# Two expert layers: indirect row writes replaced by a list of slots, row gathers by it, and a plain read at the end

### What is the reference?

```python
# first expert layer (ln_g, ln_b, W1, W2 per expert; top 2 of 8)
xn = (xt - mu) * rsqrt(var + LN_EPS)
xe = xn[None, :, :] * ln_g[:, None, :] + ln_b[:, None, :]
h = gelu(einsum('end,edh->enh', xe, W1) + b1[:, None, :], approximate=False)
y = einsum('enh,ehd->end', h, W2) + b2[:, None, :]
sel = take_along_axis(transpose(y, (1, 0, 2)), top_idx[:, :, None], axis=1)
out = (weights[:, :, None] * sel).sum(axis=1)
...
# second expert layer (top 2 of 4)
for ei in range(NUM_EXPERTS):
    g = where(topk_i == ei, w, 0.0).sum(-1)
    hh = gelu(x @ W1[ei] + b1[ei], approximate=False)
    out = out + g[..., None] * (hh @ W2[ei] + b2[ei])
```

### What was edited?

`clear_tables` goes. `place_tokens` writes no rows; the rows are saved in node order (`save_rows`), and `list_slots` inverts the places: one-hot matrices of each place's low 7 bits and its high bits are multiplied on TensorE into the list of which node each slot asks for (`asker`) and, in the second layer, the row its answer goes to (`answer`), with rows of its own for empty slots. In both layers GpSimd gathers each chunk's rows by this list into six buffers. In the first layer (`fed_experts`) the scatters of 256 columns stand between the gathers, unrolled, eight columns to a chunk; answers and mix stay as before, and 200 columns are left to `sum_cells`. In the second (`listed_experts`, whose TensorE, ScalarE and VectorE parts are those of the first but for the number of waits on the stores) GpSimd scatters the answers to the rows of their node and choice, and `mix_rows` reads them with ten plain transfers, mixes, and stores the output in pieces.

```diff
 @phase
-def clear_tables(g, tag, tables):
...
@@ -2070,6 +2044,7 @@
         ch.step(dve.tensor_tensor(total[:, :, :], total[:, :, :], by_expert, ALU.mult))
         ch.step(dve.tensor_reduce(place_f[:, :], total[:, :, :].rearrange("p n j -> p j n"), AX, ALU.add))
         dve.tensor_copy(places[:, :], place_f[:, :]).then_inc(placed, 1)
+        dve.wait_ge(placed, 1)
...
+
+    if slots is None:
+        return
 
...
-def routed_experts(g, tag, slots, made, owners, w1, b1, w2, b2, ln_g, ln_b):
+def list_slots(g, tag, places, asker, answer):
...
+    turns, cols = places.shape[1], asker.shape[1]
+    pieces = 5
+    step = turns // pieces
+    trash = turns * P
...
+    def _(dve):
+        ch = Chain(dve, chain)
+        ch.inc(dve.tensor_scalar(low_i[:, :], places[:, :], P - 1, None, ALU.bitwise_and))
+        ch.step(dve.tensor_scalar(high_i[:, :], places[:, :], 7, None, ALU.logical_shift_right))
+        ch.inc(dve.tensor_copy(low[:, :], low_i[:, :]))
+        ch.inc(dve.tensor_copy(high[:, :], high_i[:, :]))
+        dve.wait_ge(lane_done, 1)
+        ch.step(dve.tensor_copy(lane[:, :], p_lane))
+        ch.step(dve.tensor_scalar(after_lane[:, :], lane[:, :], float(trash + P), None, ALU.add))
+        shape = [P, turns, cols]
+        ch.step(dve.tensor_tensor(high_hot[:, :, :], high[:, :].unsqueeze(2).to_broadcast(shape),
+                                  g.count_bf[:, 0:cols].unsqueeze(1).to_broadcast(shape), ALU.is_equal))
+        dve.tensor_scalar(marked[:, :, 0, :], high_hot[:, :, :], lane[:, 0:1], None, ALU.mult).then_inc(marked_ready, 1)
+        dve.tensor_tensor(marked[:, :, 1, :], high_hot[:, :, :],
+                          g.count_bf[:, 1:turns + 1].unsqueeze(2).to_broadcast(shape), ALU.mult).then_inc(
+                              marked_ready, 1)
+        for k in range(pieces):
+            some = slice(k * step, (k + 1) * step)
+            wide = [P, step, P]
+            dve.tensor_tensor(low_hot[:, some, :], low[:, some].unsqueeze(2).to_broadcast(wide),
+                              g.count_bf[:, 0:P].unsqueeze(1).to_broadcast(wide), ALU.is_equal).then_inc(low_ready, 1)
+        dve.wait_ge(listed, 1)
+        ch.step(dve.tensor_copy(turn_of[:, :], p_list[:, cols:2 * cols]))
+        ch.inc(dve.scalar_tensor_tensor(out=row_of[:, :], in0=turn_of[:, :], scalar=float(P), in1=p_list[:, 0:cols],
+                                        op0=ALU.mult, op1=ALU.add))
+        ch.inc(dve.tensor_scalar(second[:, :], turn_of[:, :], float(g.tiles + 1), float(-g.tiles * P), ALU.is_ge,
+                                 ALU.mult))
+        ch.step(dve.scalar_tensor_tensor(out=empty[:, :], in0=turn_of[:, :], scalar=0.0, in1=trash_row[:, :],
+                                         op0=ALU.is_equal, op1=ALU.mult))
+        ch.inc(dve.scalar_tensor_tensor(out=second[:, :], in0=row_of[:, :], scalar=float(-P), in1=second[:, :],
+                                        op0=ALU.add, op1=ALU.add))
+        if answer is not None:
+            ch.inc(dve.scalar_tensor_tensor(out=answer[:, :], in0=row_of[:, :], scalar=float(-P), in1=empty[:, :],
+                                            op0=ALU.add, op1=ALU.add))
+        ch.wait()
+        ch.step(dve.tensor_scalar(asker[:, :], second[:, :], 0.0, None, ALU.max))
+
+    @block.tensor
+    def _(pe):
+        pe.matmul(p_lane, g.before_bf[:, :], g.ones_bf[:, 0:1], start=True, stop=True).then_inc(lane_done, 1)
+        pe.wait_ge(marked_ready, 2)
+        for j in range(turns):
+            if j % step == 0:
+                pe.wait_ge(low_ready, j // step + 1)
+            mm = pe.matmul(p_list[:, 0:2 * cols], low_hot[:, j, :], marked[:, j, :, :].rearrange("p k c -> p (k c)"),
+                           start=j == 0, stop=j == turns - 1)
+        mm.then_inc(listed, 1)
+
+
+@phase
+def save_rows(g, tag, y, table, ready=None):
+
+    step = 5
+    saved = g.sem(f"{tag}_saved")
+    block = g.block
+    @block.sync
+    def _(sp):
+        for t in range(0, g.tiles, step):
+            if ready is not None:
+                sp.wait_ge(ready, t + step)
+            sp.dma_start(table[t * P:(t + step) * P, :].rearrange("(t p) d -> p t d", p=P),
+                         y[:, t:t + step, :]).then_inc(saved, 16)
+        sp.wait_ge(saved, 16 * (g.tiles // step))
+
+
...
+def fed_experts(g, tag, table, made, asker, owners, w1, b1, w2, b2, ln_g, ln_b, beside):
...
-    rows = sb("rows", [P, 2, subs, dim])
+    held = 6
+    rows = sb("rows", [P, held, subs, dim])
+    at = ctx.enter_context(nc.sbuf_tensor(f"{tag}_at", [P, SLOTS], I32))
+    what = ctx.enter_context(nc.sbuf_tensor(f"{tag}_what", [P, SLOTS], I32))
...
-            if c >= 2:
-                sp.wait_ge(s["turned"], c - 1)
-            sp.dma_start(rows[:, c % 2, :, :], slots[c * CHUNK:(c + 1) * CHUNK, :].rearrange(
-                "(j p) d -> p j d", p=P)).then_inc(rows_in[c % 2], 16)
...
 
+    @block.gpsimd
+    def _(pool):
+        def fetch(c):
+            if c >= held:
+                pool.wait_ge(s["turned"], c - held + 1)
+            for j in range(subs):
+                of = c * subs + j
+                pool.indirect_dma_start(
+                    out=rows[:, c % held, j, :], out_offset=None, in_=table,
+                    in_offset=bass.IndirectOffsetOnAxis(ap=asker[:, of:of + 1], axis=0)).then_inc(rows_in[c % held], 16)
+
+        def scatter(n, words, place, to, since):
+            for h in range(2):
+                half = slice(h * HALF, (h + 1) * HALF)
+                if n:
+                    for b in range(h * HALF, (h + 1) * HALF):
+                        pool.wait_ge(scattered[b], n * 16)
+                now = slice(since + h * HALF, since + (h + 1) * HALF)
+                pool.tensor_copy(at[:, half].bitcast(U16), place[:, now].bitcast(U16)).then_inc(staged, 1)
+                pool.tensor_copy(what[:, half].bitcast(U16), words[:, now].bitcast(U16)).then_inc(staged, 1)
+                pool.wait_ge(staged, n * 4 + h * 2 + 2)
+                for b in range(h * HALF, (h + 1) * HALF):
+                    pool.indirect_dma_start(
+                        out=to, out_offset=bass.IndirectOffsetOnAxis(ap=at[:, b:b + 1], axis=0),
+                        in_=what[:, b:b + 1], in_offset=None).then_inc(scattered[b], 16)
+
+        for c in range(held):
+            fetch(c)
+        n = 0
+        for words, place, to, since, until in beside:
+            for first in range(since, until, SLOTS):
+                scatter(n, words, place, to, first)
+                if n + held < chunks:
+                    fetch(n + held)
+                n += 1
+        for c in range(n + held, chunks):
+            fetch(c)
+        for b in range(SLOTS):
+            pool.wait_ge(scattered[b], 16 * n)
...
-            pe.wait_ge(rows_in[c % 2], 16 * (c // 2 + 1))
+            pe.wait_ge(rows_in[c % held], 16 * subs * (c // held + 1))
...
+def listed_experts(g, tag, table, made, asker, answer, owners, w1, b1, w2, b2, ln_g, ln_b):
...
+    @block.gpsimd
+    def _(pool):
+        def fetch(c):
+            if c >= held:
+                pool.wait_ge(s["turned"], c - held + 1)
+            for j in range(subs):
+                at = c * subs + j
+                pool.indirect_dma_start(
+                    out=rows[:, c % held, j, :], out_offset=None, in_=table,
+                    in_offset=bass.IndirectOffsetOnAxis(ap=asker[:, at:at + 1], axis=0)).then_inc(rows_in[c % held], 16)
+
+        for c in range(held):
+            fetch(c)
+        for c in range(chunks):
+            for j in range(subs):
+                at = c * subs + j
+                pool.wait_ge(s["out_ready"], at + 1)
+                pool.indirect_dma_start(
+                    out=made, out_offset=bass.IndirectOffsetOnAxis(ap=answer[:, at:at + 1], axis=0),
+                    in_=outs[:, c % 2, j, :], in_offset=None).then_inc(stored[c % 2], 16)
+            if c + held < chunks:
+                fetch(c + held)
+        for k in range(2):
+            pool.wait_ge(stored[k], 16 * subs * cdiv(chunks - k, 2))
+
...
+def mix_rows(g, tag, made, shares, nodes_x, out):
...
+    pieces = g.tiles // step
+    whole = g.nodes // P
+    rows = g.scope.enter_context(g.nc.sbuf_tensor(f"{tag}_rows", [P, 2, g.tiles, g.dim], F32))
+    by_pick = made[0:2 * g.tiles * P, :].rearrange("(k t p) d -> p k t d", k=2, p=P)
...
+    def _(sp):
+        for b in range(pieces):
+            tiles = slice(b * step, (b + 1) * step)
+            for k in range(2):
+                sp.dma_start(rows[:, k, tiles, :], by_pick[:, k, tiles, :]).then_inc(got[b], 16)
+        for b in range(pieces):
+            since, until = b * step, min((b + 1) * step, whole)
+            sp.wait_ge(mixed, 2 * until)
+            sp.dma_start(out[since * P:until * P, :].rearrange("(t p) d -> p t d", p=P),
+                         nodes_x[:, since:until, :]).then_inc(stored, 16)
+        sp.wait_ge(mixed, 2 * g.tiles)
```

(232 more changed lines are left out.)

41 lines of the change are left out of this document (28 added, 13 removed).

### What does the profiler show before the change?

One profiled execution on the slowest core, in us unless ns is written; L12 is line 12 of the kernel. 1 busy time (PEld: TensorE's weight loads), 2 busy tenths in 40 slices (PEclk: granted clock), 3 DMA queues, 4 the chain that ended last, 5 costly groups with the idle time before them and its releaser, 6 DMA issues. The chain is left out here.

```text
span 7083.6 us, 91221 instructions
## 1 busy us (share of the span) xinstructions
PE 5474.1 (77%) x24270; PEld 3285.7 (46%) x24271; DVE 3395.7 (48%) x9196; ACT 1981.7 (28%) x3867; POOL 3252.6 (46%) x3954
## 2 busy tenths in 40 slices
PE   7759769877737684994666999999999999766365
PEld 1124224433313343882224565666666665644254
DVE  7832882177787761116998232333333322344312
ACT  0311141122224411222775222232322322122111
POOL 3776777777777755666700715600000000177112
PEclk9779979988969986997996999999999999755587
DMA  3023012344414314673005422222222221101055
GB/s 113 16 58 96 3 23 84 95 124 131 128 31 119 100 13 127 190 199 80 1 3 193 96 83 86 85 93 79 87 80 88 84 86 59 34 8 8 12 187 165
DMA packets 511130, 592.87 MB, mean 84 GB/s; under 512 B 179281, under 2 KB 429852, under 8 KB 510844
## 3 DMA queue, kind: packets, MB, share of 16 engines
q1 hardware_dynamic: 394428, 445.71, 20.1%
q0 software_dynamic: 116416, 143.55, 8.6%
HBM read 398.49 MB, written 187.14 MB: 83 GB/s over the span
## 5 line engine op out<-in xcount | busy, mean ns | idle before, releaser
L2859 PE MATMUL gg_p_all<-gg_edges,gg_tail 128*128 128x384 bf16 (+2 forms) x2700 | 840.8, 312 | 0.0
L3067 DVE SCALAR_TENSOR_TENSOR gg_gates<-gg_into,gg_per_edge,gg_p_all 128x384 f32<-128x384 uint16 (+2 forms) x216 | 123.8, 575 | 1088.7 <-PE gg_p_all L2887 1088.7
L2859 PE MATMUL gg_p_all<-gg_edges,nodes 128*128 128x384 bf16 (+2 forms) x2700 | 602.3, 313 | 35.4 <-DMA gg_much_rows<-row_table,gg_who 30.4
L2859 PE MATMUL gg_p_all<-gg_edges,gg_main 128*128 128x384 bf16 (+2 forms) x2700 | 600.1, 312 | 25.5 <-DMA gg_much_rows<-row_table,gg_who 25.5
L3257 POOL DMA_INDIRECT gs_from_rows<-src_table,gat_src_row x312 | 294.9, 945 | 484.2 <-SPq L133 389.4
L2931 ACT CAST gg_edges<-gg_packed 128x3200 bf16<-128x3200 uint16 x150 | 427.9, 2853 | 226.2 <-DMA gg_packed<-cell_counts 226.2
L1223 POOL DMA_INDIRECT hs_keys<-kv_table,hgt_key_row x416 | 394.3, 948 | 144.8 <-issue 79.8
L527 POOL DMA_INDIRECT hgt_once<-hgt_scatter_what,hgt_scatter_at x392 | 403.3, 1029 | 118.6 <-issue 89.1
L527 POOL DMA_INDIRECT hgt_sorted<-hgt_scatter_what,hgt_scatter_at x392 | 391.7, 999 | 117.6 <-issue 85.1
L2482 PE MATMUL ce_p_cell<-ce_hot_at,e_picks 128*128 128x512 f16 (+1 forms) x1280 | 251.9, 325 | 232.5 <-DVE ce_hot_at L2427 166.0
L3133 POOL DMA_INDIRECT gg_main<-row_table,gg_who x3 | 2.9, 955 | 930.6 <-DMA row_table<-gg_tail 930.6
(11 more groups left out here) (606 smaller groups left out, 11496.5 us busy)
## 6 DMA issues: line engine op xcount, KB each, us to landing
gg_packed<-cell_counts SPq DMA_DIRECT2D x150, 800.0 KB
e_w<-in_L_ffn_W_dram SPq DMA_DIRECT2D x64, 1024.0 KB
kv_table<-hp_kr SPq DMA_DIRECT2D x50, 1024.0 KB
e_w<-in_L_ffn_W_dram SPq DMA_DIRECT2D x56, 512.0 KB
cell_counts<-cell_acc SPq DMA_DIRECT2D x5, 4000.0 KB
row_table<-nodes SPq DMA_DIRECT2D x42, 384.0 KB
row_table<-gg_tail SPq DMA_DIRECT2D x84, 192.0 KB
row_table<-gg_main SPq DMA_DIRECT2D x42, 384.0 KB
```

The source lines that it names most:

```text
L2859: pe.matmul(p_all[:, half, 0:n], part_of(step, t, part)[:, half * P:(half + 1) * P], edges[:, turn % 2, t, 0:n], start=t == 0 and part == ...
```

### How long did it take before?

| what | before |
|---|---|
| time, median of three runs | 7076.26 us |
| the profiled execution's own time | 7085.41 us |
| its span in the profile | 7083.6 us |
| busy, share of the span: PE, PEld, DVE, ACT, POOL | 77%, 46%, 48%, 28%, 46% |
| granted TensorE clock, mean | 0.866 |
| moved by DMA | 592.87 MB, 84 GB/s |
| first layer's slot writes (L2091), first issue | 2685.4 us |
| first expert stage | 2755 to 3232 us |
| second expert stage | 6774 to 7001 us |
| last stretch, the output's store | 7067 to 7083 us, 200 GB/s |

### What was expected?

Placings and end were taken as bound by GpSimd's indirect transfers, expert stages by TensorE, sums by VectorE; 38 - 2 + 43 - 2 - 2 - 2 + 39 = 112 us off 7076 gave 6964 us, range 6935 to 6990.

### Did it help?

The kernel now needs 1.7% less time.

The changed kernel takes 6962.09 us, median of four runs (6958.47 to 6968.94), beside 7078.49 us for the kernel before in the same session: a ratio of 0.9833, 95% interval 0.9821 to 0.9844. The profiled execution took 6967.2 us from first to last instruction, with a mean granted TensorE clock of 0.875 (before: 7083.6 us, 0.866). 570.63 MB were moved, 22 MB less.

The account below looks back on a forecast made before the run.

Parts of the forecast that it names:

- The placings: Where tokens are placed: the list takes about 32 us instead of 70, then 22 instead of 65, less 2 each.
- less 2 for a gather that lands later than the plain load did: Start of each layer's expert stage: gathered rows arrive later than plainly loaded ones, costing 2 us per layer.
- The end: Last stage: plain reads and a store in pieces at 230 GB/s take 42 us, a gain of 39.
- The scattered answers: End of the second layer's expert stage: scattering the answers closes it 2 us later.
- GpSimd under TensorE in the first expert stage: First expert stage: 256 columns (378 us) and 64 gathers (83 us) take GpSimd 461 of about 475 us.
- The cells' sums: Sums of the cells, where VectorE is full: 200 columns instead of 144 finish before it, costing perhaps 2 us.
- The clearing: Dropped clearing of tables: it lay beside longer work, so removing it gives nothing.
- The way to a slower kernel: Gathers and scattered answers queue behind weight loads; 60 chunks wait 2.5 us each, 150 us, about 7114 us; slower 0.02.

### Why was the prediction right, and where its terms were off?

Predicted were 6964 us, 112 us less than before; measured are 6962.09 us, ratio 0.9833 (0.9821 to 0.9844). The cause of the gain is the one named: three stretches in which GpSimd issued 50 indirect transfers one after another, with TensorE idle, are replaced by shorter work. In the two traces the two placings up to the first answer product give 42.2 and 47.7 us, the end gives 46.3 us. That the gain, 116.4 us in one session, comes so near the 112 is in good part luck: the three gains were said 20 us too small together, and what came back 16 us too small. Point by point:

- **The placings: 36 and 41 us said, 42.2 and 47.7 us found.** With the 50 writes of each layer put back beside the list, and all else as changed, the kernel took 7071.15 us, about 100 us more than the changed one, so these writes are the cause and not the dropped clearing. Three terms are off. The first is the stretch before the change: I took 70 and 65 us from windows that end with GpSimd's writes, but from the places to the next stage it was 72.2 and 70.4 us, as the stage change after the writes holds a drain of GpSimd of 4.13 us. With the list it is 29.0 us in the first layer, normalising included, and 19.8 us in the second, a little under the 32 and 22 us estimated. The second is the "less 2 for a gather that lands later than the plain load did": from the next stage's start to the first transposes it was 2.7 and 2.6 us, and is 9.0 and 8.7 us, a loss of 6 us in each layer. The third was not in the sum: from the first transposes to the first answer product the kernel gained 5.3 and 3.2 us, since the second chunk's transposes waited 11.0 us for their rows before, and 5.5 us for VectorE after (second layer: 6.94 and 3.25 us, for rows both times). These are the first layer's, before and after:

```profile
2769.85 1.08 PE L2177 MATMUL e_p_turn<-ident,e_rows 128*128 128x128 f32 x4 [11.00 <-DMA e_rows<-slots]
```

```profile
2728.70 1.09 PE L2292 MATMUL e_p_turn<-ident,e_rows 128*128 128x128 f32 x4 [5.51 <-DVE e_xe L2356]
```

- **The end: 39 us said, 46.3 us found.** I took 230 GB/s, from the 200 of the closing store; the reads and stores together ran at 279 GB/s over 35 us, the reads at 348 GB/s from 6934 to 6946 us and the stores after them at 321 GB/s. The 200 GB/s was a mean over 16 us with a stage change at its start and a nearly idle DMA at its end: from 7070 to 7078 us the old store ran at 337 GB/s. So the rate is the term that was mis-sized. The first line is of the kernel before, the others of the one after:

```profile
7070.00:7078.00 8.00, 0.00 (x0) 0.00 (x0) 0.00 (x0) 0.00 (x0) 0.00 (x0) 0.50 1.01 337
```

```profile
6934.00:6946.00 12.00, 0.00 (x0) 0.00 (x0) 7.35 (x17) 0.00 (x0) 0.00 (x0) 0.50 1.07 348
6946.00:6962.00 16.00, 0.00 (x0) 0.00 (x0) 14.76 (x34) 0.00 (x0) 0.00 (x0) 0.50 0.96 321
```

  With the gathering end and the late store put back (answers stored plainly in both kernels) the end took 81.4 us instead of 35.2.
- **The scattered answers: 2 us said, 14.6 us found.** This step failed: "the scattered answers close the last expert stage 2 us later". The stage's change took 9.1 us more, and the stage itself 5.5 us more. With the answers stored plainly instead, the change of stage took 4.0 us and the stage 200.4 us against 204.2. I had priced the landing of the last scatter, and missed the drain, 9.20 us after 112 indirect transfers, which starts when all have landed. Of the 5.5 us in the stage, 3.8 went with the scatters, 3.0 of them as waits of TensorE for the expert's weights; the other 1.7 us stay open.
- **GpSimd under TensorE in the first expert stage: it fits, as said, but with more room.** I said 461 of 475 us. Its last scatter started 429 us after the stage's first gather, and its drain of 8.06 us ended 31 us before TensorE did. The term that was too high is the column at 1.48 us, read from the old loop: there a group of four took 5.9 us from start to start, in the unrolled rounds it takes 5.4 us, 1.34 per column. With 312 columns instead of 256 GpSimd was the limit: 37.4 us lost in that stage, 2.4 us won back in the sums, about 29 us in the time.
- **The cells' sums: 2 us said, 2.0 us found**, for 200 columns instead of 144 beside a full VectorE.
- **The clearing: nothing said, nothing found.** The first layer's places were made at 2684.1 us against 2682.8 us before. No run put the clearing back alone.
- **The way to a slower kernel** was that chunks wait for gathers and scatters behind weight loads. Of its 150 us, 5.5 us are there, all in the second layer; from the first answer product on, the first layer took as long as before to within 0.1 us.

The main cause of the measured outcome: the loops of indirect transfers that GpSimd ran with TensorE idle went off the path, worth 36.9 + 5.3 + 44.5 + 3.2 + 46.3 = 136.2 us by the traces. Of that, 9.1 us came back as GpSimd's drain at the end of the last expert stage and 5.5 us inside it, 2.0 us in the sums, and 3.3 us in stretches that the change doesn't touch. Such stretches drift by up to 9 us from one trace to another, and a part of that is TensorE's granted clock: from 2640 to 2660 us it was 0.50 in three of the six traces and 0.66 or 0.67 in the other three, and TensorE got through 100 or 101 matmuls there in the former and 128 to 131 in the latter, worth 5.6 of the 8.8 us between the two traces furthest apart. Before and after the change it was 0.50 both times, so it doesn't explain the 3.3 us. Those, and why the grant differed, stay open.

### What carries over to other kernels?

A loop of indirect transfers is priced by its issue, 1.25 to 1.28 us each here, so it belongs beside another engine's work; where nothing runs beside it, turn it round: build the list on idle engines, gather by it inside the stage that is bound elsewhere, and read the result plainly. Count what GpSimd does after its last transfer too: a stage that ends with it pays the drain, here 0.083 us for each indirect transfer of up to 112, and nothing if its last transfer is issued well before the other engines end. How full an engine may be made in another's shadow is found at the edge: beside the first expert stage's gathers, 256 columns of scatters left 31 us, and 312 cost 37 us.

### What did the runs show of the hardware?

GpSimd's drain at a stage's end, where all transfers have landed before it, grew with the number of indirect transfers, not with their bytes: 4.13 us after 50 transfers of 128 rows of 1 KB, 4.63 us after 56 of 128 words of 4 bytes, 9.20 us after 112. Above 112 this doesn't go on (8.06 us after 320, 3.16 us after 144). Where GpSimd doesn't wait for the landings first, the record begins before the last gathers are issued and is longer (8.96 us after 56 gathers, 11.8 to 12.0 us after 50).

A GpSimd row write that began beside a VectorE operation with two inputs of 2800 elements lasted 3.36 and 3.40 us instead of 0.97, and ended 1.1 and 0.8 us after that operation of 3.07 us had; in the first layer, beside two such operations of 3.48 us, two writes lasted 3.91 and 3.81 us. The Trainium skill, page "SBUF — State Buffer", section "SBUF: two separate sides", says that the port pair shared by the two is "an **exclusive lock**, not a bandwidth split", held by an operation of VectorE in a 2-port mode, or by one with two inputs in SBUF against a GpSimd operation that reads SBUF. The trace agrees for these four writes. It shows less for five others in each layer: they began about 0.25 us before a two-input comparison of 1.48 us ended, ran on beside the next one and took 1.10 us, and the comparisons kept their 1.48 us.

Ten plain transfers of 5 x 128 rows of 1 KB, two per group, moved 348 GB/s with the DMA all busy, where the gathers of as many rows before the change moved 99 GB/s. The store of the output in one piece, before the change, ran at 337 GB/s while it moved; with the idle ends of its stretch it was 200.
